# Row normalisation of a projection stage moved between engines: ScalarE with a per-row scale and shift in place of VectorE's subtract and multiply

## The chip, the cores and the metric

The kernel runs as one program on one core of a Trainium2 chip. The metric is the device time of one execution in microseconds (us). The engines are named as in the profile: PE is TensorE, which multiplies matrices (PEld its weight loads), DVE is VectorE, ACT is ScalarE, POOL is GpSimd, and SP issues transfers. Each engine works through its own list of instructions, and semaphores alone order one engine against another. SBUF is the on-chip memory, with 128 partitions; PSUM holds PE's results.

## The reference

Sixteen sequences of 257 tokens (a class token and 256 others) with 256 channels go through five parts. The part that matters here is the head of the second attention layer: each row is normalised over its 256 channels, projected to queries, keys and values, and queries and keys are rotated by position. Cut to this:

```
def _layernorm(x, axis=-1, eps=1e-05):
    m = jnp.mean(x, axis=axis, keepdims=True)
    v = jnp.var(x, axis=axis, keepdims=True)
    return (x - m) / jnp.sqrt(v + eps)
...
    h = _L0_tok_ref(x, ...)                       # token mixing
    h = jnp.concatenate([cls_tok, h], axis=1)
    h = h + _L0_attn_ref(_layernorm(h), ...)      # a recurrence over positions
    h = h + _L0_ffn_ref(_layernorm(h), ...)       # a mixture of experts
    h = h + _L1_attn_ref(_layernorm(h), W_Q, W_K, W_V, W_O)
    h = h + _L1_ffn_ref(_layernorm(h), ...)       # a quantised gated layer
```

## The kernel before

The program is a row of stages, each a block of its own that all engines enter and leave together: the tokenizer, the recurrence, routing, the experts, `queries_keys_values` (called the projection stage here; its tiles carry the prefix `pj_`), attention, and the last feed-forward layer. The residual `H` stays in SBUF as 34 tiles of 128 rows by 256 channels.

The projection stage handles the tiles in 17 pairs, `k` = 0 to 16, which are the 16 sequences and the class rows. The work on one pair, with the engine and the line of the profile:

- `moments`: DVE takes the mean and variance of each row into `mv` (`bn_stats` L1572, `bn_aggr` L1575).
- `root`: POOL makes `rstd` from the variance, an addition of epsilon (L1470) and a power of -0.5 (L1471).
- `normalise`: DVE writes `xp = (H - mean) * rstd`, one `tensor_scalar` for each of the two tiles (L1583).
- `turn_x`: PE transposes `xp` into `ps_xT` (four transposes, L1498), and `copy_x` on ACT copies it to `xT` (L1539).
- the projection proper: PE multiplies `xT` by the weights into `ps_qk` and `ps_v` (L1512). These are two halves, one for each tile, of six matmuls, which the trace lists as twelve rows.
- `rotate`: DVE multiplies `ps_qk` by cosines and sines into `straight` and `crossed` (L1596, L1597, L1599, two of each), and `add` on POOL sums the two into `qkv` (L1475, 128 x 1024). ACT copies the values out of `ps_v` (L1545).

No scheduler moves anything: the order on each engine is the order in which the code is written. A turn `k` of the loop holds, on DVE, `normalise(k+2)`, `moments(k+3)`, `rotate(k)`; on PE, `turn_x(k+1)` and the projection of `k`; on ACT, `copy_x(k+1)` and, once the projection is done, the copy of the values; on POOL, `root(k+3)` and `add(k)`. The tiles `xp`, `mv`, `rstd`, `straight`, `crossed` and `ps_xT` exist once, `xT`, `ps_qk` and `ps_v` twice. So `normalise(k)` waits until the transposes of `k-1` have read `xp`, `rotate` waits for the previous `add`, and `turn_x(k)` waits for `copy_x(k-1)`.

The recurrence stage further up normalises its own rows in the other way already, with the tiles `rec_shift`, `rec_rstd` and `rec_xn`. Its `root` has four POOL instructions (L519 to L522), and ACT applies scale and shift (L633).

Of the kernel before, what the change touches and what calls it, by code (L numbers as in the profile page):

```python
# [6 lines left out]
P = 128  # L7
# [24 lines left out]
ALU = mybir.AluOpType  # L32
ACT = mybir.ActivationFunctionType
# [1344 lines left out]
def queries_keys_values(nc, H, qkv, class_keys, vcls, args):  # L1378
# [5 lines left out]
    with ExitStack() as stack:  # L1384
        m = Memory(nc, stack, "pj_")
# [4 lines left out]
        mhalf = m.sb("mhalf", [P, 2])  # L1390
        eps = m.sb("eps", [P, 2])
        stats = m.sb("stats", [P, 2, 6])
        mv = m.sb("mv", [P, 2, 2])
        rstd = m.sb("rstd", [P, 2])
        xp = m.sb("xp", [P, 2, D])
        xT = [m.sb(f"xT{b}", [P, 2, 2 * P]) for b in range(2)]
        straight = m.sb("straight", [P, 2, 2 * D])
# [9 lines left out]
        consts = m.sem("consts")  # L1407
# [3 lines left out]
        rstd_done = m.sem("rstd_done")  # L1411
        xp_done = m.sem("xp_done")
        xT_done = m.sem("xT_done")
# [12 lines left out]
        def by_pair(x):  # L1426
            return x.rearrange("p (q e t) j -> p q e t j", e=2, t=2)
# [4 lines left out]
        def exists(k, last=PAIRS - 1):  # L1432
            return not isinstance(k, int) or k <= last

        def all_turns(engine, turn):

            pairs = (PAIRS - 3) // 2
            with engine.Fori(0, pairs) as i:
                turn(2 * i, 0)
                turn(2 * i + 1, 1)  # L1440
            for k in range(2 * pairs, PAIRS):
                turn(k, k % 2)
# [12 lines left out]
        @block.gpsimd  # L1455
        def _(pool):
            pool.sem_inc(added, 1)
            nc.gpsimd.memset(mhalf[:, :], -0.5).then_inc(consts, 1)
            nc.gpsimd.memset(eps[:, :], EPS).then_inc(consts, 1)
            nc.gpsimd.memset(ident[:, :], 0.0).then_inc(consts, 1)  # L1460
            pool.wait_ge(consts, 3)
            nc.gpsimd.affine_select(out=ident[:, :], in_=ident[:, :], compare_op=ALU.not_equal, fill=1.0,
                                    base=0, pattern=[[-1, P]], channel_multiplier=1).then_inc(ident_done, 1)
            nc.gpsimd.memset(kpad[:, :, :, :, :], 0.0).then_inc(zeroed, 1)
            steps = Steps(pool, m.sem("pool_rstd"), 1)

            def root(k):
                steps.round(k)
                pool.wait_ge(var_done, k + 1)
                steps.then_wait(nc.gpsimd.tensor_tensor(rstd[:, :], mv[:, :, 1], eps[:, :], ALU.add))  # L1470
                nc.gpsimd.tensor_tensor(rstd[:, :], rstd[:, :], mhalf[:, :], ALU.pow).then_inc(rstd_done, 1)  # L1471

            def add(k):
                pool.wait_ge(turned, k + 3)
                nc.gpsimd.tensor_tensor(qkv[:, bass.ds(2 * k, 2), 0:2 * D], straight[:, :, :], crossed[:, :, :],  # L1475
                                        ALU.add).then_inc(added, 1)

            root(0)
            root(1)
            root(2)  # L1480
            with pool.Fori(0, PAIRS - 3) as k:
                root(k + 3)
                add(k)
            add(PAIRS - 3)
            add(PAIRS - 2)
# [45 lines left out]
        @block.scalar  # L1531
        def _(act):
            act.sem_inc(v_copied, 2)

            def copy_x(k, b):
                act.wait_ge(xT_done, k + 1)
                if not isinstance(k, int) or k >= 2:
                    act.wait_ge(p_done, k - 1)
                nc.scalar.activation(xT[b][:, :, :], ps_xT[:, :, :], ACT.Copy).then_inc(xT_copied, 1)  # L1539

            def turn(k, b):
                if exists(k + 1):
                    copy_x(k + 1, 1 - b)
                act.wait_ge(p_done, k + 1)
                nc.scalar.activation(qkv[:, bass.ds(2 * k, 2), 2 * D:3 * D], ps_v[b][:, :, :], ACT.Copy)\  # L1545
                    .then_inc(v_copied, 1)

            copy_x(0, 0)
            all_turns(act, turn)

            keys = by_pair(ps_qk[0][:, 0, 1, :].rearrange("p (h j) -> p h j", h=AH))
            act.wait_ge(zeroed, 1)
            for slot in (0, 2):
                for t in range(2):
                    last = nc.scalar.activation(kpad[:, :, t, :, slot * DH:(slot + 1) * DH].bitcast(F32R),
                                                keys[:, :, :, t, :], ACT.Copy)
            last.then_inc(high_done, 1)
            act.wait_ge(kT_done, 1)
            nc.scalar.activation(class_keys[:, :, :], ps_kT[:, :, 0:NB], ACT.Copy).then_inc(keys_done, 1)
            act.wait_ge(cls_turned, 1)  # L1560
            nc.scalar.activation(qkv[:, CLS:NT, 0:P], ps_xT[:, :, 0:P], ACT.Copy)

        @block.vector
        def _(dve):
# [3 lines left out]

            def moments(k):
                stat_steps.round(k)  # L1570
                for s in range(2):
                    last = nc.vector.bn_stats(stats[:, s, :], H[:, bass.ds(2 * k + s, 1), :])  # L1572
                stat_steps.then_wait(last, (consts_in, 3 * 16))
                for s in range(2):
                    last = nc.vector.bn_aggr(mv[:, s, :], stats[:, s, :])  # L1575
                last.then_inc(var_done, 1)

            def normalise(k):
                dve.wait_ge(rstd_done, k + 1)
                if not isinstance(k, int) or k > 0:  # L1580
                    dve.wait_ge(xT_done, k)
                for s in range(2):
                    last = nc.vector.tensor_scalar(xp[:, s, :], H[:, bass.ds(2 * k + s, 1), :],  # L1583
                                                   mv[:, s, 0:1], rstd[:, s:s + 1], ALU.subtract, ALU.mult)
                last.then_inc(xp_done, 1)

            def rotate(k, b):

# [12 lines left out]
                last.then_inc(turned, 1)  # L1601

            def turn(k, b):
                if exists(k + 2):
                    normalise(k + 2)
                if exists(k + 3):
                    moments(k + 3)
                if exists(k + 1):
                    rotate(k, b)

            for k in range(2):
                moments(k)
                normalise(k)
            moments(2)
            all_turns(dve, turn)

            dve.wait_ge(high_done, 1)
            keys = by_pair(ps_qk[0][:, 0, 1, :].rearrange("p (h j) -> p h j", h=AH))
            for t in range(2):
                last = nc.vector.tensor_tensor(kpad[:, :, t, :, DH:2 * DH], keys[:, :, :, t, :],  # L1620
                                               kpad[:, :, t, :, 0:DH], ALU.subtract)
# [819 lines left out]
```

## Time and profile before

| | |
|---|---|
| median of 3 runs | 2728.01 us (2725.67 to 2730.44) |
| profiled execution, its own time | 2725.32 us |
| span of the profiled execution | 2723.4 us |
| mean granted clock of PE, of full speed | 0.922 |
| PE busy over the span | 2267.0 us (83%) |
| DVE busy over the span | 1854.5 us (68%) |
| ACT busy over the span | 967.5 us (36%) |
| POOL busy over the span | 889.9 us (33%) |

The span runs from the first to the last instruction; the execution's own time is 1.9 us longer. The shares are averages over stages with different limits, so they say little about one stage. The projection stage lies between 1811 and 1932 us of the span.

### The profile page before, as it was taken

The numbers are of one execution on the slowest core, as the hardware profiler recorded it, in microseconds if no ns is written. First come the engines' busy times: TensorE is split into PE (matmuls) and PEld (weight loads), VectorE is DVE, ScalarE is ACT, GpSimd is POOL, SyncE is SP. The second block draws the span as 40 slices with busy tenths as digits, with TensorE's granted clock in tenths as the row PEclk, the third lists the DMA queues.
The fourth block names the chain that finished last, engine by engine and source line by source line (L and its number), as shares of the span: only waits on it lengthen the run. The fifth ranks groups of instructions, "written<-read, shape, count | busy, mean of one in ns | idle before, by whom it ended". The sixth has DMA issues, their size and how long they took to land. (4 is left out here: it accounts for less than half of the span.)

```text
span 2723.4 us, 38435 instructions
## 1 busy us (share of the span) xinstructions
PE 2267.0 (83%) x11782; PEld 1788.6 (66%) x11782; DVE 1854.5 (68%) x3991; ACT 967.5 (36%) x2529; POOL 889.9 (33%) x1455
## 2 busy tenths in 40 slices
PE   7966888886669999999999999869789899656665
PEld 4645776765558888888888888757566666423333
DVE  4856999994535555555555554769589888778887
ACT  1113333333213323332322323211267667444444
POOL 2447888862450000000000000645544444111121
PEclk9988999995789999999999999979799999878887
DMA  2113000001142333233554552310000000100000
GB/s 62 54 37 153 0 0 0 0 0 41 58 157 101 136 116 132 100 128 117 190 183 160 188 184 106 90 51 0 3 7 4 6 6 4 55 8 13 13 13 14
DMA packets 60007, 183.40 MB, mean 67 GB/s; under 512 B 8782, under 2 KB 47247, under 8 KB 53408
## 3 DMA queue, kind: packets, MB, share of 16 engines
q1 hardware_dynamic: 42784, 155.18, 15.9%
q0 software_dynamic: 6272, 16.85, 2.0%
q10 hardware_dynamic: 10880, 10.49, 1.1%
q8 instruction: 37, 0.61, 0.1%
q14 instruction: 34, 0.28, 0.0%
HBM read 148.85 MB, written 33.64 MB: 67 GB/s over the span
## 5 line engine op out<-in xcount | busy, mean ns | idle before, releaser
L1235 PE MATMUL ex_ps_up<-ex_xT,ex_wt 128*128 128x256 f32 x2560 | 573.1, 380 | 11.4 <-DMA ex_b<-experts_b_dram 11.3
L1235 PEld LDWEIGHTS ex_ps_up<-ex_xT,ex_wt 128*128 128x128 f32 x2560 | 482.3, 190 | 82.5 <-issue 18.0
L1207 POOL DMA_INDIRECT ex_routed<-ys_dram,place x66 | 65.5, 993 | 936.3 <-DMA ys_dram<-ex_yrow 916.5
L1323 DVE SCALAR_TENSOR_TENSOR ex_gl<-ex_ps_up,ex_wt,ex_x 128x256 f32<-128x256 f32 x320 | 140.1, 479 | 262.1 <-ACT ex_x L1276 262.1
L1235 PE MATMUL ex_ps_up<-ex_xT,shared_w 128*128 128x256 f32 x1088 | 246.2, 384 | 4.1 <-DVE ex_glc L1327 3.5
L1276 ACT ACTIVATE ex_x<-ex_ps_up,ex_wt 128x256 f32<-128x256 f32 x320 | 134.1, 470 | 274.1 <-PE ex_ps_up L1235 274.1
L1235 PEld LDWEIGHTS ex_ps_up<-ex_xT,shared_w 128*128 128x128 f32 x1088 | 208.2, 193 | 33.4 <-issue 4.6
L1281 ACT ACTIVATE ex_th<-ex_glc 128x256 f32<-128x256 f32 x228 | 95.0, 416 | 360.8 <-DVE ex_glc L1327 360.8
L527 POOL TENSOR_TENSOR rec_nrm<-rec_ss,rec_half 128x65 f32<-128x65 f32 x16 | 176.8, 11048 | 15.3 <-DVE rec_ss L717 15.3
L587 PE MATMUL rec_ps_sk<-rec_T,rec_ident 128*128 128x264 f32 (+1 forms) x480 | 130.0, 432 | 51.3 <-DVE rec_T L733 51.1
L1330 DVE SCALAR_TENSOR_TENSOR ex_gate<-ex_th,ex_glc 128x256 f32<-128x256 f32 x228 | 97.1, 426 | 110.0 <-ACT ex_th L1281 110.0
L1738 POOL CAST at_pad<-qkv 128x64 fp32r (+1 forms) x512 | 98.2, 236 | 180.2 <-PE at_ps_n L1785 180.1
L587 PEld LDWEIGHTS rec_ps_sk<-rec_T,rec_ident 128*128 128x128 f32 x480 | 100.5, 215 | 80.7 <-DVE rec_T L733 63.3
L1245 PE MATMUL ex_ps_y<-ex_wt,ex_hT 128*128 128x256 f32 x640 | 146.9, 383 | 5.1 <-DVE ex_hT L1332 5.1
L1323 DVE SCALAR_TENSOR_TENSOR ex_gl<-ex_ps_up,shared_w,ex_x 128x256 f32<-128x256 f32 x136 | 59.5, 479 | 126.2 <-ACT ex_x L1276 126.2
L1245 PEld LDWEIGHTS ex_ps_y<-ex_wt,ex_hT 128*128 128x128 f32 x640 | 119.7, 190 | 28.8 <-DVE ex_hT L1332 12.8
L1942 DVE COPY at_pT<-at_ps_t 128x768 f32<-128x768 f32 x128 | 121.3, 947 | 4.0 <-PE at_ps_t L1813 4.0
L1897 ACT ACTIVATE at_pr<-at_ps_s,at_nmx 128x257 f32<-128x257 f32 x256 | 121.4, 474 | 0.0
L587 PE MATMUL rec_ps_sq<-rec_Tq,rec_ident 128*128 128x256 f32 (+1 forms) x512 | 117.1, 383 | 2.3 <-ACT rec_th L662 2.3
L1813 PE MATMUL at_ps_t<-at_ident,at_pr 128*128 128x128 f32 x768 | 110.7, 281 | 6.7 <-ACT at_pr L1897 5.0
L1895 ACT ACTIVATE at_pr<-at_ps_s,at_nmx 128x129 f32<-128x129 f32 x256 | 94.0, 367 | 56.4 <-DVE at_nmx L1936 55.9
L587 PEld LDWEIGHTS rec_ps_sq<-rec_Tq,rec_ident 128*128 128x128 f32 x512 | 96.3, 190 | 16.5 <-DVE rec_Tq L758 2.6
(283 smaller groups left out, 4684.8 us busy)
## 6 DMA issues: line engine op xcount, KB each, us to landing
ex_wt<-experts_dram SPq DMA_DIRECT2D x40, 2568.0 KB, 9.4
xs_dram<-rec_zero_rows SPq DMA_DIRECT2D x10, 1024.0 KB, 12.2
ex_xrow<-xs_dram SPq DMA_DIRECT2D x40, 256.0 KB, 3.0
ys_dram<-ex_yrow ACTq DMA_DIRECT2D x40, 256.0 KB, 3.1
ex_b<-experts_b_dram SPq DMA_DIRECT2D x41, 128.0 KB, 3.1
tok_xa<-tok_x_dram SPq DMA_DIRECT2D x16, 260.0 KB
tok_xr<-tok_xr_dram SPq DMA_DIRECT2D x16, 256.0 KB, 2.8
out_dram<-ff_res SPq DMA_DIRECT2D x32, 128.0 KB, 1.7
```

Source lines behind the costliest of these rows:

```text
L527: nc.gpsimd.tensor_tensor(nrm[:, :], ss[:, :], half[:, :], ALU.pow).then_inc(nrm_done, 1)
L587: last = nc.tensor.matmul(out[:, 0:(hi - lo) * BW], ident[:, :], product[:, j, lo:hi, :].rearrange("p u i -> p (u i)"), start=j == 0, stop ...
L1235: last = nc.tensor.matmul(ps_up[h % 2][:, w, k, :], w13[t.w][:, c, w, k, h * P:(h + 1) * P], xT[t.b][:, c, :], start=c == 0, stop=c == 1)
L1245: last = nc.tensor.matmul(ps_y[:, s, :], hT[t.b][:, h, s * P:(s + 1) * P], w2[t.w][:, h, :], start=h == 0, stop=h == CH - 1)
L1276: last = nc.scalar.activation(x3[:, k, :], ps_up[h % 2][:, 1, k, :], ACT.Identity, bias=b13[t.w][:, h, 1, k:k + 1])
L1281: nc.scalar.activation(th[:, :], glc[:, 0, :], ACT.Tanh, scale=1.702).then_inc(th_done, 1)
L1323: last = nc.vector.scalar_tensor_tensor(gl[:, k, :], ps_up[h % 2][:, 0, k, :], b13[t.w][:, h, 0, k:k + 1], x3[:, k, :], ALU.add, ALU.mult)
L1330: tail_steps.then_wait(nc.vector.scalar_tensor_tensor(gate[:, :], th[:, :], 1.0, glc[:, 0, :], ALU.add, ALU.mult))
L1738: last = nc.gpsimd.tensor_copy(to[:, a, :, :, slot * DH:(slot + 1) * DH].bitcast(F32R), x[a])
L1813: last = nc.tensor.transpose(ps_t[:, hh, c * P:(c + 1) * P], pr[r % 2][:, hh, col:col + P], ident[:, :])
L1897: last = nc.scalar.activation(pr[r % 2][:, hh, B_KEYS], ps_s[r % 2][:, hh, B_KEYS], ACT.Exp, bias=nmx[:, r % 2, hh, 1:2], scale=QK, accum_ ...
L1942: nc.vector.tensor_copy(pT[r % 2][:, :, :], ps_t[:, :, 0:3 * P]).then_inc(pT_copied, 1)
```

## The change

`normalise` moves from DVE to ACT and becomes `xp = H * rstd + shift`, one ACTIVATE for each tile with a per-row scale and a per-row bias. POOL's `root` makes `shift = -mean * rstd` with two more multiplications, and waits until ACT has read the previous `rstd` and `shift`. `moments(k)` on DVE now waits until `root(k-1)` has read `mv`. The stage's opening runs three `moments` on DVE, and ACT's list opens with `normalise(0)`, `copy_x(0)`, `normalise(1)`.

```diff
@@ queries_keys_values
+        minus = m.sb("minus", [P, 2])
+        shift = m.sb("shift", [P, 2])
...
+            nc.gpsimd.memset(minus[:, :], -1.0).then_inc(consts, 1)
+            pool.wait_ge(consts, 4)
...
             def root(k):
                 steps.round(k)
                 pool.wait_ge(var_done, k + 1)
+                if not isinstance(k, int) or k > 0:
+                    pool.wait_ge(xp_done, k)
+                nc.gpsimd.tensor_tensor(shift[:, :], mv[:, :, 0], minus[:, :], ALU.mult)
                 steps.then_wait(nc.gpsimd.tensor_tensor(rstd[:, :], mv[:, :, 1], eps[:, :], ALU.add))
-                nc.gpsimd.tensor_tensor(rstd[:, :], rstd[:, :], mhalf[:, :], ALU.pow).then_inc(rstd_done, 1)
+                steps.then_wait(nc.gpsimd.tensor_tensor(rstd[:, :], rstd[:, :], mhalf[:, :], ALU.pow))
+                nc.gpsimd.tensor_tensor(shift[:, :], shift[:, :], rstd[:, :], ALU.mult).then_inc(rstd_done, 1)
...
@@ block.scalar
+            def normalise(k):
+                act.wait_ge(rstd_done, k + 1)
+                if not isinstance(k, int) or k > 0:
+                    act.wait_ge(xT_done, k)
+                for s in range(2):
+                    last = nc.scalar.activation(xp[:, s, :], H[:, bass.ds(2 * k + s, 1), :].rearrange("p o d -> p (o d)"),
+                                                ACT.Identity, bias=shift[:, s:s + 1], scale=rstd[:, s:s + 1])
+                last.then_inc(xp_done, 1)
+
             def turn(k, b):
                 if exists(k + 1):
                     copy_x(k + 1, 1 - b)
+                if exists(k + 2):
+                    normalise(k + 2)
                 act.wait_ge(p_done, k + 1)
...
+            normalise(0)
             copy_x(0, 0)
+            normalise(1)
...
@@ block.vector
             def moments(k):
                 stat_steps.round(k)
+                if not isinstance(k, int) or k > 0:
+                    dve.wait_ge(rstd_done, k)
...
-            def normalise(k):
-                dve.wait_ge(rstd_done, k + 1)
-                if not isinstance(k, int) or k > 0:
-                    dve.wait_ge(xT_done, k)
-                for s in range(2):
-                    last = nc.vector.tensor_scalar(xp[:, s, :], H[:, bass.ds(2 * k + s, 1), :],
-                                                   mv[:, s, 0:1], rstd[:, s:s + 1], ALU.subtract, ALU.mult)
-                last.then_inc(xp_done, 1)
...
             def turn(k, b):
-                if exists(k + 2):
-                    normalise(k + 2)
                 if exists(k + 3):
                     moments(k + 3)
                 if exists(k + 1):
                     rotate(k, b)
 
-            for k in range(2):
+            for k in range(3):
                 moments(k)
-                normalise(k)
-            moments(2)
             all_turns(dve, turn)
```

What this makes of the lists is shown at three places. The first is DVE's loop body, its first half (an even turn), before the change. REGISTER_ALU and ISA rows work out addresses and counts.

```order
957 L1581 REGISTER_ALU
958 L1583 ISA
959 L1583 TENSOR_SCALAR pj_xp<-H,pj_mv,pj_rstd 128x256
960 L1583 ISA
961 L1583 TENSOR_SCALAR pj_xp<-H,pj_mv,pj_rstd 128x256
962 L1572 ISA
963 L1572 BN_STATS pj_stats<-H 128x6
964 L1572 ISA
965 L1572 BN_STATS pj_stats<-H 128x6
966 L54 REGISTER_ALU
967 L1575 BN_AGGR pj_mv<-pj_stats 128x2 x2
```

The same place after the change, with the first instruction of `rotate` behind it:

```order
955 L1594 ISA
956 L1594 BN_STATS pj_stats<-H 128x6
957 L1594 ISA
958 L1594 BN_STATS pj_stats<-H 128x6
959 L54 REGISTER_ALU
960 L1597 BN_AGGR pj_mv<-pj_stats 128x2 x2
961 L1602 REGISTER_ALU
962 L1609 TENSOR_TENSOR pj_straight<-pj_ps_qk,pj_cos 128x512
```

The two `TENSOR_SCALAR` are gone, so that `moments` comes straight behind the previous turn's `rotate`.

The second place is ACT's loop body, the same half, before the change:

```order
477 L1539 ACTIVATE pj_xT<-pj_ps_xT 128x512
478 L1544 REGISTER_ALU
479 L1545 ISA
480 L1545 ACTIVATE qkv<-pj_ps_v 128x2x256
481 L1536 REGISTER_ALU
```

And after it:

```order
479 L1546 ACTIVATE pj_xT<-pj_ps_xT 128x512
480 L1549 REGISTER_ALU
481 L1553 ISA
482 L1553 ACTIVATE pj_xp<-H,pj_shift,pj_rstd 128x256
483 L1553 ISA
484 L1553 ACTIVATE pj_xp<-H,pj_shift,pj_rstd 128x256
485 L1562 REGISTER_ALU
486 L1563 ISA
487 L1563 ACTIVATE qkv<-pj_ps_v 128x2x256
```

The normalisation stands between the copy of the transposes and the copy of the values, which waits for the projection.

The third place is POOL's loop body, which is one turn, before the change:

```order
157 L1470 TENSOR_TENSOR pj_rstd<-pj_mv,pj_eps 128x2
158 L1471 TENSOR_TENSOR pj_rstd<-pj_rstd,pj_mhalf 128x2
159 L1474 REGISTER_ALU
160 L1475 ISA
161 L1475 TENSOR_TENSOR qkv<-pj_straight,pj_crossed 128x2x512
```

And after it:

```order
165 L1475 TENSOR_TENSOR pj_shift<-pj_mv,pj_minus 128x2
166 L1476 TENSOR_TENSOR pj_rstd<-pj_mv,pj_eps 128x2
167 L56 ISA
168 L1477 TENSOR_TENSOR pj_rstd<-pj_rstd,pj_mhalf 128x2
169 L56 REGISTER_ALU
170 L1478 TENSOR_TENSOR pj_shift<-pj_shift,pj_rstd 128x2
171 L1482 ISA
172 L1482 TENSOR_TENSOR qkv<-pj_straight,pj_crossed 128x2x512
```

`root` has grown from two instructions to four, ahead of the large addition. PE's and SP's lists are as they were.

## Rows read from the trace of the kernel before

**Rows 1.** Timeline of one turn: start us, duration us, engine, instruction [idle before <-releaser]

```profile
1902.04 2.77 DVE L1583 TENSOR_SCALAR pj_xp<-H,pj_mv,pj_rstd 128x256 f32 x2
1902.32 2.35 POOL L1475 TENSOR_TENSOR qkv<-pj_straight,pj_crossed 128x1024 f32 x1 [1.64 <-DVE pj_crossed L1599]
...
1904.73 0.74 DVE L1572 BATCH_NORM_STATS2 pj_stats<-H 128x6 f32 x2
1904.87 0.66 PE L1498 MATMUL pj_ps_xT<-pj_ident,pj_xp 128*128 128x128 f32 x4 [0.28 <-DVE pj_xp L1583]
...
1905.36 1.89 PE L1512 MATMUL pj_ps_qk<-pj_w,pj_xT 128*128 128x256 f32 x8
...
1905.78 0.69 DVE L1596 TENSOR_TENSOR pj_straight<-pj_ps_qk,pj_cos 128x512 f32<-128x512 f32 x1
...
1908.31 2.77 DVE L1583 TENSOR_SCALAR pj_xp<-H,pj_mv,pj_rstd 128x256 f32 x2
```

**Rows 2.** Busy time of each engine over thirteen steady turns

```profile
core 0: us, PE busy (x) PEld busy (x) DVE busy (x) ACT busy (x) POOL busy (x), PEclk, DMA share, GB/s
1836.90:1917.83 80.93, 75.89 (x367) 63.43 (x366) 79.59 (x156) 15.80 (x27) 42.16 (x39) 1.00 0.00 0
```

**Rows 3.** Waits, same thirteen turns: us in total, times, longest

```profile
PE pj_ps_xT L1498 <- DVE pj_xp L1583: 5.0, 13, 0.5
```

**Rows 4.** The line of the normalisation: duration ns min/median/max

```profile
L1583 DVE TENSOR_SCALAR pj_xp<-H,pj_mv,pj_rstd x34: 403/412/2480, 1818.6 to 1914.8; 128x256 f32 x28, 128x256 f32<-128x256 f32 x6
```

**Rows 5.** Timeline of PE: starts of halves and transposes

```profile
1828.16 1.89 PE L1512 MATMUL pj_ps_qk<-pj_w,pj_xT 128*128 128x256 f32 x8
...
1830.76 0.60 PE L1498 MATMUL pj_ps_xT<-pj_ident,pj_xp 128*128 128x128 f32 x4
...
1831.19 1.89 PE L1512 MATMUL pj_ps_qk<-pj_w,pj_xT 128*128 128x256 f32 x8
...
1836.90 1.89 PE L1512 MATMUL pj_ps_qk<-pj_w,pj_xT 128*128 128x256 f32 x8
...
1917.83 1.89 PE L1512 MATMUL pj_ps_qk<-pj_w,pj_xT 128*128 128x256 f32 x8
```

**Rows 6.** Timeline of the stage's opening

```profile
1817.27 0.25 DVE L1575 BATCH_NORM_AGGREGATE pj_mv<-pj_stats 128x2 f32<-128x6 f32 x2
...
1818.64 0.74 DVE L1583 TENSOR_SCALAR pj_xp<-H,pj_mv,pj_rstd 128x256 f32<-128x256 f32 x2 [1.12 <-POOL pj_rstd L1471]
...
1821.47 0.74 DVE L1583 TENSOR_SCALAR pj_xp<-H,pj_mv,pj_rstd 128x256 f32<-128x256 f32 x2 [1.08 <-POOL pj_rstd L1471]
...
1823.25 3.62 PE L1512 MATMUL pj_ps_qk<-pj_w,pj_xT 128*128 128x256 f32 x8
```

**Rows 7.** Timeline of the recurrence's opening, where ACT normalises

```profile
190.11 1.09 ACT L633 ACTIVATE rec_xn<-H,rec_shift,rec_rstd 128x256 f32<-128x256 f32 x2 [17.25 <-POOL rec_shift L522]
190.96 0.25 DVE L711 BATCH_NORM_AGGREGATE rec_mv<-rec_stats 128x2 f32<-128x6 f32 x2
...
191.34 0.20 POOL L519 TENSOR_TENSOR rec_shift<-rec_mv,rec_minus 128x2 f32<-128x2 f32 x1 [1.27 <-DVE rec_mv L711]
...
192.54 0.19 POOL L522 TENSOR_TENSOR rec_shift<-rec_shift,rec_rstd 128x2 f32<-128x2 f32 x1
...
192.96 1.08 ACT L633 ACTIVATE rec_xn<-H,rec_shift,rec_rstd 128x256 f32<-128x256 f32 x2
```

**Rows 8.** Timeline of the recurrence: DVE's moments beside a large POOL addition

```profile
340.21 3.15 POOL L536 TENSOR_TENSOR H<-H,rec_o 128x512 f32 x1 [0.19 <-POOL rec_o L534]
342.16 0.74 DVE L708 BATCH_NORM_STATS2 rec_stats<-H 128x6 f32 x2
```

**Rows 9.** Timeline of the recurrence: small POOL instructions beside large DVE products

```profile
318.87 2.26 DVE L758 TENSOR_TENSOR rec_Tq<-rec_S,rec_kvq 128x2048 f32<-128x2048 f32 x1
319.03 2.15 POOL L519 TENSOR_TENSOR rec_shift<-rec_mv,rec_minus 128x2 f32<-128x2 f32 x1 [1.05 <-DVE rec_mv L711]
321.04 2.28 DVE L733 TENSOR_TENSOR rec_T<-rec_S,rec_kn 128x2048 f32<-128x2048 f32 x1
321.14 2.24 POOL L520 TENSOR_TENSOR rec_rstd<-rec_mv,rec_eps 128x2 f32<-128x2 f32 x1
```

**Rows 10.** Busy time and granted clock (PEclk, 1.00 is full speed) in the opening

```profile
1826.00:1828.00 2.00, 2.00 (x7) 1.55 (x6) 0.49 (x3) 0.00 (x0) 0.89 (x2) 0.51 0.00 0
```

More of the change, by code:

```diff
@@ L1460, in _ @@
             nc.gpsimd.memset(ident[:, :], 0.0).then_inc(consts, 1)
-            pool.wait_ge(consts, 3)
+            nc.gpsimd.memset(minus[:, :], -1.0).then_inc(consts, 1)
+            pool.wait_ge(consts, 4)
             nc.gpsimd.affine_select(out=ident[:, :], in_=ident[:, :], compare_op=ALU.not_equal, fill=1.0,
@@ L1464, in _ @@
             nc.gpsimd.memset(kpad[:, :, :, :, :], 0.0).then_inc(zeroed, 1)
-            steps = Steps(pool, m.sem("pool_rstd"), 1)
+            steps = Steps(pool, m.sem("pool_rstd"), 2)
             def root(k):
```

## The prediction

> **What bounds the kernel now.** The stages follow one another, so what counts is the time from the first to the last projection of this one stage; I read the timeline of a turn first. DVE has no gap in it: `normalise` starts at 1902.04, and the next turn's at 1908.31, 6.27 us later, with the other DVE work packed between [rows 1]. The busy times of thirteen turns say the same: DVE works 79.59 of 80.93 us, PE 75.89, POOL 42.16 and ACT 15.80 [rows 2]. The view of waits names what PE's 5.0 idle microseconds waited for: DVE's `xp`, once in every turn [rows 3]. So DVE bounds the stage, with PE close behind it.
>
> The reader should see why DVE is full. The two `tensor_scalar` of a turn take 2.77 us together [rows 1], where in the opening the same two take 0.74 us [rows 6]. By its line, one lasts 412 ns at the median and 2480 ns at most [rows 4]. In every steady turn POOL's large addition, 2.35 us long, runs at that moment, and DVE's pair ends only just after it (1902.32 + 2.35 = 1904.67, against 1904.73 for the next DVE instruction) [rows 1]. Some 2.03 us of each turn are therefore a wait behind POOL, filed as busy time.
>
> **The change part by part.**
>
> *Removed from DVE.* From `normalise` to the following `moments` it is 1904.73 - 1902.04 = 2.69 us [rows 1]. Without them DVE's turn is 6.27 - 2.69 = 3.58 us. This cannot all be gained, since PE is next. What PE needs for a turn without waiting is read where it did not wait: one half of a projection takes 1830.76 - 1828.16 = 2.60 us, the transposes 1831.19 - 1830.76 = 0.43 us, so a turn takes 2 x 2.60 + 0.43 = 5.63 us [rows 5]. Before, thirteen turns took 1917.83 - 1836.90 = 80.93 us, or 6.225 each [rows 5]. The gain is 0.595 a turn, 7.7 us over thirteen. The turn ahead of them took 1836.90 - 1831.19 = 5.71 and gives 0.1 more. The turns before and after these had PE at full work already. Sum here: 7.8 us. A lower bound is the idle time that the view of waits gives, 5.0 us [rows 3]; it is lower because a waiting PE also loses the overlap of one instruction's end with the next one's start. I take 7.8, since it comes from start to start.
>
> *Added to ACT.* Two ACTIVATEs with a scale and a shift per row take 1.09 us in the recurrence, on the same shape [rows 7]. ACT was busy 15.80 / 13 = 1.2 us a turn [rows 2], and comes to 2.3 of 5.63. Its place matters more. `normalise(k+2)` waits for the transposes of `k+1`, which open PE's turn `k`, and stands behind `copy_x(k+1)`. It should be finished some 2.3 us into that turn (0.5 for the transposes, 0.7 for the copy, which by ACT's 27 instructions in 15.80 us takes 0.59 and something to start, and 1.1), and is wanted at 5.6. That margin of 3.3 us hides it. Queued behind it is the copy of the values, which waits for the end of the projection at 5.8 anyway.
>
> *Added to POOL.* `root` goes from two to four instructions. In the recurrence, undisturbed, it takes 192.54 + 0.19 - 191.34 = 1.39 us from first to last [rows 7]. With the addition of 2.35 and the handing over, POOL needs 3.9 of 5.63 us. Counted from the start of PE's turn `k+1`: `rotate(k)` takes 1908.31 - 1905.78 = 2.53 us [rows 1], starts at 0.2, when the last matmul of `k` has ended, and ends at 2.7; `add(k)` ends at 5.15 with 0.1 for the handing over, `root(k+4)` runs until 6.6, which is 1.0 into the following turn, and `add(k+1)` is due there at 2.7. The margin is 1.7 us. What is queued behind `root` is `add`, and behind that the next `rotate`, with 0.6 us more of margin.
>
> *The new waits.* `moments(k)` waits for `root(k-1)`, finished 1.0 us into a turn, and starts at 2.7: free. `root(k)` waits for `normalise(k-1)`, finished at 2.3 in its turn, and starts at 5.15: free.
>
> *Moved beside POOL's addition.* `moments` now comes right behind `rotate`, at the very moment of the addition, where `normalise` stood. Below, it costs nothing: in the recurrence two `bn_stats` took 0.74 us in the middle of a POOL addition of 3.15 us [rows 8]. Above, the first of them inherits the stall of 2.03 us, and DVE's turn is 3.58 + 2.03 = 5.61 us. I take the lower end, as it is the same instruction on the same tile; but even the upper one is within PE's 5.63. The Trainium skill ("SBUF — State Buffer", section "Who interferes with whom") has a rule for it: fp32 `tensor_scalar` from SBUF to SBUF can take the port pair that DVE shares with GpSimd, as an exclusive lock, while a DVE instruction with one SBUF input outside those modes does not contend. The rows agree on both instructions; by the rule the sum is the same 7.8, and if it were wrong for `bn_stats` PE would still be the bound. The page also says that whichever starts first keeps the lock; the rows have DVE start 0.28 us first and lose.
>
> *The opening.* Here everything is on the path, and the change costs. From the end of the first variance (1817.27 + 0.25) to `normalise` it was 1818.64 - 1817.52 = 1.12 us [rows 6]. With four instructions in `root` it is, from the variance's end (190.96 + 0.25) to the last of them (192.54 + 0.19), 192.73 - 191.21 = 1.52 us and the step to ACT, some 0.03 [rows 7]: 0.43 later. ACT takes 1.09 for 0.74, another 0.35. The second pair follows the first by 1821.47 - 1818.64 = 2.83 before and 192.96 - 190.11 = 2.85 in the recurrence [rows 6, 7], so it adds nothing. The first projection, at 1823.25 before, comes 0.8 us later. The ends of this are 0, if the clock hides it, and 0.8 with a clock step on top: PE ran at half speed (0.51 of 2.4 GHz, hence 1.2) until about 1828 [rows 10], and its first eight rows took 3.62 us against 1.89 at full speed [rows 5, 6]. If the rise to 2.4 GHz comes so late that eight more rows run slow, 3.62 - 1.89 = 1.7 us are lost; if it comes no later than before, half of the 0.8 is given back.
>
> *The end* of the stage hangs on the last projection and ACT's small copies behind it, which do not change. Attention and the last layer start from there and move as a whole.
>
> *Sum.* 7.8 - 0.8 = 7.0 us. The profiled execution, 2725.3 us of its own time (span 2723.4 and 1.9 around it), would come to 2718.3. The median of the three runs is 2.7 above the profiled one, so it goes to 2728.0 - 7.0 = 2721.0 us.
>
> **The rivals.**
>
> *PE does not reach 5.63 (part of the gain is missing).* The 0.43 for the transposes rests on a single undisturbed place, outside the loop's branch back. If each turn keeps 0.2 us of start cost, which the waits of before covered, the gain is 13 x 0.395 + 0.1 - 0.8 = 4.4 us: 2723.6. With the lower bound from the waits and a late clock step it is 5.0 - 0.8 - 1.7 = 2.5: 2725.5. Against it stands that the early turns show PE's rows start to start without a gap.
>
> *Nothing is gained, since the stall moves on.* `bn_stats` waits for the addition longer than `tensor_scalar` did, for instance with both of its pair, or `bn_aggr` too. DVE's turn would have to grow from 5.61 to over 6.2 before the gain is gone; with 0.3 us more the gain is 13 x 0.3 - 0.8 = 3.1 us, so 2724.9. Rows 8 speak against it.
>
> *Slower: POOL becomes the bound.* The small instructions of `root` can be held up beside DVE. In the recurrence two of them took 2.15 and 2.24 us, exactly as long as DVE's products of 2.26 and 2.28 beside them, instead of 0.20 [rows 9]. With two such hold-ups `root` takes 1.39 + 4.0 = 5.4 us, POOL's turn 5.4 + 2.35 + 0.15 = 7.9 us, and the kernel 14 x (7.9 - 6.2) = 24 us more and 0.8 for the opening: 2753. It decides from a `root` of 3.7 us on (6.2 - 2.5). What speaks against it: there, both of DVE's inputs lie in SBUF, while the products of `rotate`, which run beside `root` here, read one input from PSUM, and `root` waits with nothing else beside it.
>
> *The change does not do what it says.* POOL's and ACT's rows show that `normalise` leaves DVE; nothing else moves. I give this no share.
>
> **How the numbers follow.** The forecast with PE as the bound near 5.63 us and a gain of about 7: 0.70. Part of the gain missing: 0.17. The stall that moves on: 0.08. POOL as the bound: 0.05, of which nearly all is slower. The likeliest case's time is 2721.0. The range reaches down to 7.8 + 1.7 for a clock step in favour and about 1.5 us of scatter between runs (2717.0), and up to the low end of the missing-gain case, 2725.5. A difference of 0.2%, 5.5 us, is about what a measurement of this kernel can tell from no change. A gain of 7.0 is only 1.5 us above this, so that a clock step or the scatter carries a part of the first case (0.05 to 0.1) below it, and the second and third cases lie below it: faster 0.64, same 0.31, slower 0.05.
>
> **What would show it.** The profile after should have: starts of `turn_x` 5.6 to 5.7 us apart, PE busy without waits for `xp`; DVE idle for some 2 us a turn, waiting for the projection; `bn_stats` at 0.41 us beside POOL's addition; ACT's pair 1.1 us, over 3 us before PE asks for it; `root` 1.4 us; the first projection 0.8 us later after the first variance. The prediction is wrong if PE still waits for something in each turn (ACT's `xp` or DVE's `rotate`), or if the clock in this stage or in attention is granted otherwise than before.

## The result and the profile after

The changed kernel takes 2720.25 us, the median of 9 runs (2714.37 to 2722.30), against 2728.01 us of the kernel before on the same chip (9 runs, 2725.36 to 2733.11). The ratio on record is 0.9969, with a 95% interval of 0.9958 to 0.9979 (the quotient of the two medians is 0.9972). A later comparison on another chip gave 0.9975 (0.9965 to 0.9985).

The first view of the profile after is the timeline around one steady turn, the place of [rows 1]. PE's two rows of transposes mark the turn.

```profile
1862.28 0.60 PE L1505 MATMUL pj_ps_xT<-pj_ident,pj_xp 128*128 128x128 f32 x4
...
1863.09 0.59 ACT L1546 ACTIVATE pj_xT<-pj_ps_xT 128x512 f32<-128x512 f32 x1
...
1863.56 1.08 ACT L1553 ACTIVATE pj_xp<-H,pj_shift,pj_rstd 128x256 f32 x2
...
1865.01 0.74 DVE L1594 BATCH_NORM_STATS2 pj_stats<-H 128x6 f32 x2
...
1865.29 2.35 POOL L1482 TENSOR_TENSOR qkv<-pj_straight,pj_crossed 128x1024 f32 x1 [1.91 <-DVE pj_crossed L1612]
...
1867.60 0.20 POOL L1475 TENSOR_TENSOR pj_shift<-pj_mv,pj_minus 128x2 f32<-128x2 f32 x1
...
1867.90 0.60 PE L1505 MATMUL pj_ps_xT<-pj_ident,pj_xp 128*128 128x128 f32 x4
...
1868.10 0.69 DVE L1609 TENSOR_TENSOR pj_straight<-pj_ps_qk,pj_cos 128x512 f32<-128x512 f32 x1 [2.00 <-PE pj_ps_v L1519]
```

The turn takes 1867.90 - 1862.28 = 5.62 us, and PE has no bracket with a wait any more. ACT's pair is finished at 1864.64, 3.26 us before PE begins the next transposes. DVE's `bn_stats` pair takes 0.74 us, though POOL's addition of 2.35 us starts in the middle of it. DVE now waits 2.00 us a turn for PE: the engine that set the pace follows.

The busy times over the same thirteen turns (the view of [rows 2]) say it in one line:

```profile
core 0: us, PE busy (x) PEld busy (x) DVE busy (x) ACT busy (x) POOL busy (x), PEclk, DMA share, GB/s
1840.24:1913.29 73.05, 73.05 (x367) 64.36 (x365) 44.83 (x127) 26.85 (x53) 45.52 (x63) 1.00 0.00 0
```

Thirteen turns took 80.93 us before and take 73.05 now, 7.88 less. PE is busy all of it. DVE went from 79.59 to 44.83 us. Of the 34.8 us between them, 26.4 are the wait behind POOL that was filed as work (13 x 2.03).

The opening of the stage, in the timeline, answers to [rows 6]:

```profile
1820.33 0.25 DVE L1597 BATCH_NORM_AGGREGATE pj_mv<-pj_stats 128x2 f32<-128x6 f32 x2
...
1822.12 1.09 ACT L1553 ACTIVATE pj_xp<-H,pj_shift,pj_rstd 128x256 f32<-128x256 f32 x2 [17.57 <-POOL pj_shift L1478]
...
1824.99 1.09 ACT L1553 ACTIVATE pj_xp<-H,pj_shift,pj_rstd 128x256 f32<-128x256 f32 x2
...
1827.12 3.62 PE L1519 MATMUL pj_ps_qk<-pj_w,pj_xT 128*128 128x256 f32 x8
```

From the end of the first variance to the first projection it is 1827.12 - 1820.58 = 6.54 us; before it was 1823.25 - 1817.52 = 5.73 us. The opening costs 0.81 us more.

The whole stage is read between its first transfer and the end of ACT's last copy: 1927.93 - 1814.67 = 113.26 us after, from these rows of the timeline,

```profile
1814.67 0.39 SPq L1450 DMA_DIRECT2D pj_w<-att_w_dram  x1
...
1927.55 0.38 ACT L1581 ACTIVATE qkv<-pj_ps_xT 128x256 f32<-128x256 f32 x1
```

and 120.45 us before, from the same two rows of its timeline (the transfer at 1811.58, the end at 1932.03). The stage gained 7.19 us. The spans of the two profiled executions differ by less, 2723.4 - 2718.3 = 5.1 us. The stage began 3.09 us later in the second, and what lies behind it took 1.0 us less (2718.3 - 1927.93 = 790.4 us against 2723.4 - 1932.03 = 791.4). Nothing ahead of it or behind it was changed. In the fourteen profiled executions of this study the stage's first transfer lay anywhere between 1809.48 and 1817.45 us, so a single span cannot tell an effect of this size; the stage's own length can.

### The profile page after: what moved, and what is told of

Its sections match the earlier page's. It is cut to its first block and busy times, and to the rows that moved or that the text cites. A ratio compares the mean times of both kernels' runs of the same rounds, so it can differ in the third digit from the quotient of the medians.

```text
span 2718.3 us, 38511 instructions
## 1 busy us (share of the span) xinstructions
PE 2260.6 (83%) x11765; PEld 1789.7 (66%) x11782; DVE 1813.6 (67%) x3957; ACT 982.6 (36%) x2563; POOL 892.1 (33%) x1490
```

## The experiments

The main theory is this. DVE bounded the turns, and not by its work: its `tensor_scalar` pair stood beside POOL's addition and waited some 2 us behind it. The change took that pair away, and PE became the bound. The rivals are that DVE simply had too much work in any form, that PE gained from having `xp` early, and that the new chains over ACT and POOL are near a bound of their own. In the table, "stage" runs from the end of the first variance to the start of ACT's last copy, and "turns" are the distances of PE's transposes in steady state. The runs were made on several chips, and the kernel before ran beside each of them with a median between 2723.92 and 2731.01 us. So the ratios, on record for runs on the same chip, compare the rows, and the times do not. They can differ from the quotient of the medians by up to 0.0007.

| kernel | turns, us | stage, us | time, us | ratio to before (95%) |
|---|---|---|---|---|
| before | 6.12 and 6.35 | 114.13 | 2728.01 | |
| the change | 5.62 | 106.97 | 2720.25 | 0.9969 (0.9958 to 0.9979) |
| e1, other form on DVE | 5.62 | 106.43 | 2715.43 | 0.9959 (0.9943 to 0.9974) |
| e2, moments first | 6.03 and 5.67 | 109.20 | 2717.46 | 0.9967 (0.9958 to 0.9977) |
| e3, both normalise | 5.62, then 6.24 | 112.32 | 2722.09 | 0.9982 (0.9972 to 0.9991) |
| e4, ACT plus 6 copies | 5.62 | 106.97 | 2721.26, one run | |
| e5, ACT plus 14 copies | 6.64 | 120.99 | 2736.69, one run | |
| e8, POOL plus 4 powers | 6.23 and 6.40 | 118.45 | 2733.69, one run | |
| e9, between halves | 6.89 | 120.80 | 2737.68 | 1.0025 (1.0015 to 1.0034) |

**e1: the same work on DVE in another form.** The base is the kernel before.

```diff
+        ps_one = m.ps("ps_one", [P, 2, D])
...
+            nc.vector.memset(ps_one[:, :, :], 1.0).then_inc(ones_done, 1)
...
                 for s in range(2):
-                    last = nc.vector.tensor_scalar(xp[:, s, :], H[:, bass.ds(2 * k + s, 1), :],
-                                                   mv[:, s, 0:1], rstd[:, s:s + 1], ALU.subtract, ALU.mult)
+                    last = nc.vector.scalar_tensor_tensor(xp[:, s, :], H[:, bass.ds(2 * k + s, 1), :].rearrange("p o d -> p (o d)"),
+                                                          mv[:, s, 0:1], ps_one[:, s, :], ALU.subtract, ALU.mult)
```

`ps_one` is a tile of ones in PSUM. The kernel leaves out the factor `rstd`, so it is a probe of the time and no candidate.

> The kernel before, with one thing changed: DVE still normalises in the old place, but as (H - mean) times a tile of ones that lies in PSUM, instead of by two per-row values; the factor rstd is left out of the result, though DVE still waits for it. Work and order on DVE stay, only the form of the instruction changes. Theory (the gain came from ending DVE's wait behind POOL's addition): with a single SBUF input the pair takes about 0.75 us where it took 2.77, POOL's addition beside it still 2.35; PE becomes the bound at 5.62 us a turn, and as the opening is not lengthened the stage, from the end of the first variance to ACT's last copy, takes 106.2 us (114.1 before, 107.0 with the change); time about 2720. Rival (DVE had too much work, whatever form it has, or any SBUF instruction of DVE waits behind POOL): the pair stays near 2.8 us, turns stay at 6.2, stage 114, time 2728.

The timeline of a turn, where the pair stands beside the addition exactly as in [rows 1]:

```profile
1869.59 0.86 DVE L1587 SCALAR_TENSOR_TENSOR pj_xp<-H,pj_mv,pj_ps_one 128x256 f32<-128x256 f32 x2
...
1869.87 2.36 POOL L1477 TENSOR_TENSOR qkv<-pj_straight,pj_crossed 128x1024 f32 x1 [2.33 <-DVE pj_crossed L1603]
...
1870.37 0.74 DVE L1576 BATCH_NORM_STATS2 pj_stats<-H 128x6 f32 x2
```

Its place and the 0.28 us between the two starts are as before, and the pair takes 0.86 us where it took 2.77. By its line, none of the 34 instructions was longer than 479 ns. Turns fall to 5.62. The amount of DVE's work was not the trouble; the form of one instruction beside POOL was. The Trainium skill ("SBUF — State Buffer", section "Who interferes with whom") says that fp32 `tensor_scalar` can take a port pair shared with GpSimd and that an instruction with one SBUF input outside such modes does not; by that rule these are the two sides of it, and the trace agrees.

**e2: the old work in another order.** Base: the kernel before, with `mv`, `rstd` and `stats` doubled.

```diff
             def turn(k, b):
+                if exists(k + 3):
+                    moments(k + 3, 1 - b)
                 if exists(k + 2):
-                    normalise(k + 2)
-                if exists(k + 3):
-                    moments(k + 3)
+                    normalise(k + 2, b)
                 if exists(k + 1):
                     rotate(k, b)
```

> The kernel before, with DVE's order changed to moments(k+3), normalise(k+2), rotate(k), and mv, rstd and stats doubled for it. The result is the reference's; DVE does all its old work with the old instructions. Theory: moments has one SBUF input and runs beside POOL's addition at 0.74 us, so that the part of the addition that normalise then waits for is shorter by about 1.1 us: the pair takes about 1.7 us instead of 2.77, DVE's turn 5.2 to 5.4, PE bounds at 5.62 to 5.7, the stage takes 106.2 to 107.5, time about 2720. Rival (the amount of DVE work counts, not the overlap): nothing changes, stage 114, time 2728. A second rival: xp now comes so late in the turn that PE waits for it, turns of 5.8 to 6.0 us.

```profile
1867.57 0.74 DVE L1574 BATCH_NORM_STATS2 pj_stats<-H 128x6 f32 x2
1867.85 2.42 POOL L1475 TENSOR_TENSOR qkv<-pj_straight,pj_crossed 128x1024 f32 x1 [2.63 <-DVE pj_crossed L1601]
...
1868.58 2.16 DVE L1585 TENSOR_SCALAR pj_xp<-H,pj_mv,pj_rstd 128x256 f32 x2
...
1870.88 0.65 PE L1500 MATMUL pj_ps_xT<-pj_ident,pj_xp 128*128 128x128 f32 x4 [0.25 <-DVE pj_xp L1585]
```

`moments` ran beside the addition at full speed, and the pair still ended just after it (1867.85 + 2.42 = 1870.27, the pair at 1870.74). Part of the wait was filled with work, as the theory has it. But the pair took 2.04 to 2.16 us and not 1.7. Here it is the first of the two that is held until the addition is over, and the second follows it (the last section has the rows); before, the first was already past. And `xp` came so late that PE waited for it in every second turn. This is the second rival of the expectation: turns of 5.85 on average.

**e3: ACT normalises, and DVE does so too.** Base: the change.

```diff
+            def again(k):
+                dve.wait_ge(rstd_done, k + 1)
+                for s in range(2):
+                    nc.vector.tensor_scalar(spare[:, s, :], H[:, bass.ds(2 * k + s, 1), :],
+                                            mv[:, s, 0:1], rstd[:, s:s + 1], ALU.subtract, ALU.mult)
             def turn(k, b):
                 if exists(k + 3):
+                    again(k + 2)
                     moments(k + 3)
```

> The changed kernel, and in each turn DVE normalises the pair as well, in its old place and with its old instructions, into a tile that nobody reads. ACT's result is used as in the change. Theory: DVE's pair waits behind POOL's addition again (2.7 us), DVE's turn is back at 6.2 and bounds the stage, though xp is ready early: stage 107.0 + 13 x 0.6 = 114.8, time about 2728. Rival (the change helped because PE gets xp earlier, from an engine with time to spare): stage stays at 107, time 2720.

```profile
1888.19 1.09 ACT L1554 ACTIVATE pj_xp<-H,pj_shift,pj_rstd 128x256 f32 x2 [3.76 <-POOL pj_shift L1479]
...
1888.91 2.78 DVE L1620 TENSOR_SCALAR pj_spare<-H,pj_mv,pj_rstd 128x256 f32 x2
1889.19 2.35 POOL L1483 TENSOR_TENSOR qkv<-pj_straight,pj_crossed 128x1024 f32 x1 [1.13 <-DVE pj_crossed L1613]
1889.34 0.66 PE L1506 MATMUL pj_ps_xT<-pj_ident,pj_xp 128*128 128x128 f32 x4 [0.36 <-ACT pj_xp L1554]
```

A pair whose result nobody reads brings 2.78 us and turns of 6.24 back. The chain shows how: DVE delays `moments`, POOL's `root` waits for them, ACT for `root` (3.76), PE for ACT. So it is not enough for `xp` to come from a free engine. The stage, however, was 2.5 us shorter than expected. The list of turn distances is 5.62 four times, 5.68 once, and only then 6.2. The chain over ACT has over 3 us in hand, and a loss of 0.62 a turn needs five turns to use them up. The rate was right; the sum had left out the reserve.

**e4 and e5: how much ACT has in hand.** Base: the change, with copies on ACT ahead of `normalise`, six in e4 (shown) and fourteen in e5.

```diff
                 if exists(k + 2):
+                    for n in range(6):
+                        nc.scalar.activation(spare[:, n, :], w[:, 0, 0:D], ACT.Copy)
                     normalise(k + 2)
```

> The changed kernel with six copies of 128 x 256 on ACT ahead of normalise in every turn, written to a tile that nobody reads: by the step of 0.5 us or less between such instructions some 2 to 2.9 us more. Theory (ACT's xp has 3.1 to 3.3 us in hand): turns stay at 5.62, PE does not wait for xp, stage about 107 with perhaps 1 to 3 us more in the opening turns. Rival (the ACT chain is what bounds the turn now): turns grow by the 2 us or more, stage 135.

> The changed kernel with fourteen copies of 128 x 256 on ACT ahead of normalise in every turn, into a tile that nobody reads, some 4.7 us or more. This is beyond the 3.1 to 3.3 us that xp has in hand. Theory: PE waits for ACT's xp in each turn; turns of 2.4 + 4.7 + 0.15 = 7.2 us, stage about 107 + 14 x 1.6 = 129. If turns stay at 5.62, the margin was larger than the timeline shows.

Six copies took 1.94 us, and neither turns nor stage moved. Fourteen put the pair off by some 4.3 us, and turns were 6.64 on average. The waits of e5 over 48 us name the cause:

```profile
PE pj_ps_xT L1506 <- ACT pj_xp L1554: 5.6, 7, 0.8
PEld pj_ps_xT L1506 <- ACT pj_xp L1554: 4.7, 4, 1.2
```

The bound moved by 1.02 us for 4.3 us of work, so the reserve was about 3.3 us, as the timeline of the change shows (3.26). I had expected turns of 7.2, with copies that were too dear and too little overlap.

**e8: how much POOL has in hand.** Base: the change, with four more powers of 128 x 2 at the head of `root`, their results unused.

> The changed kernel with four more powers of 128 x 2 on POOL at the head of root, results unused, 0.7 us each. Theory (POOL has 1.7 us in hand per turn): root grows from 1.4 to about 4.1 us, POOL's turn to 2.35 + 4.1 + 0.2 = 6.65, so that POOL bounds the stage; turns of 6.6 us, stage about 107 + 14 x 1.0 = 121, which would be slower than the kernel before. It prices the rival in which root is held up. If turns stay at 5.62, POOL's margin was larger.

```profile
1896.62 2.69 POOL L1477 TENSOR_TENSOR pj_extra<-pj_mv,pj_mhalf 128x2 f32<-128x2 f32 x4
1896.77 0.69 DVE L1612 TENSOR_TENSOR pj_straight<-pj_ps_qk,pj_cos 128x512 f32<-128x512 f32 x1 [1.16 <-POOL qkv L1485]
...
1900.62 2.35 POOL L1485 TENSOR_TENSOR qkv<-pj_straight,pj_crossed 128x1024 f32 x1
```

POOL has hardly any idle time left and bounds the turns at 6.31 on average. The single run took 2733.69 us, more than all nine runs of the kernel before on its chip (2725.42 to 2729.39). Most of that is not the turns, which are only 0.08 us longer than the 6.23 of before. It is the opening: the first projection starts 11.62 us after the first variance (6.54 in the change, 5.73 before), since there the powers stand on the path. So the mechanism of the slower rival exists. By an estimate from these turns, a `root` loses against the change from about 3.4 us on (1.4 and the 2.0 in hand), and against the kernel before from about 4.0; the change's `root` stays at 1.4.

**e6, e7: the opening.** In the kernel before and in the change DVE's first `moments` wait 5.8 to 5.9 us for weights and tables that they do not read. e6 is the change without that wait, e7 is e2 without it.

```diff
-            dve.wait_ge(consts_in, 3 * 16)
...
-                stat_steps.then_wait(last, (consts_in, 3 * 16))
+                stat_steps.then_wait(last, None if isinstance(k, int) and k < 3 else (consts_in, 3 * 16))
```

The wait now stands ahead of the loop, on DVE and on PE.

> The changed kernel, but in the opening DVE's first three moments and PE's first transposes no longer wait for the weights and rotation tables to land (they do not read them); the wait stands ahead of the loop. Result as the reference's. Theory: in the opening all is on the path, so the 5.8 us that DVE waited for the tables shrink; the first projection comes 8 to 8.5 us after the stage's first transfer is issued, where it was 12.45, the later turns stay at 5.62; about 4 us gained on the change, 2716, ratio to before 0.9955. Rival (the opening is bound by the weights' arrival for the first projection): less than 1 us gained, 2720.

> The kernel before with DVE's order moments, normalise, rotate (mv, rstd, stats doubled) and the early opening of the previous kernel together; ACT has no part in normalising. Result as the reference's. Theory: turns near 5.62 as with the change, an opening that is 0.8 us shorter than the previous kernel's: about 2715, ratio 0.9952. Rival: xp comes late in each turn, 13 x 0.1 to 0.3 us lost, which makes it equal to or up to 3 us slower than the previous kernel.

In e6 the first projection starts 8.16 us after the first transfer (12.45 in the change), the stage takes 108.97 us from there (113.26), and the time is 2715.92 us, ratio 0.9951 (0.9937 to 0.9964). e7 has the shorter opening (7.23 us) but the late `xp` of e2: stage 109.85, 2717.62 us, ratio 0.9964 (0.9950 to 0.9978). It went as its rival had it.

**e9, e10, e12: the pair moved to where POOL adds nothing.** Base: the kernel before. e10 and e12 have the early opening as well, and e12 doubles `straight` and `crossed`. e11 is the changed kernel again.

```diff
             def turn(k, b):
-                if exists(k + 2):
-                    normalise(k + 2)
+                if exists(k + 1):
+                    rotate(k, b, [0])
                 if exists(k + 3):
-                    moments(k + 3)
+                    normalise(k + 3)
+                if exists(k + 4):
+                    moments(k + 4)
                 if exists(k + 1):
-                    rotate(k, b)
+                    rotate(k, b, [1])
```

Not shown: only the first half of `rotate` waits and only the second signals, and the opening and POOL's `root` run one pair further ahead.

> The kernel before, with DVE's turn reordered so that its tensor_scalar pair never meets POOL's addition: first half of rotate(k), normalise(k+3), moments(k+4), second half of rotate(k). Result as the reference's; DVE keeps all its instructions in their old form, ACT takes no part. Theory (what cost time was the overlap alone): the pair takes 0.74 us again, DVE's turn comes to 4.3 us, PE bounds at 5.62, xp is ready over 3 us early, and the opening keeps its old length: stage from the first variance 106.2 to 106.5 us (107.0 with the change, 114.1 before), time about 2719, ratio 0.997. Rival (DVE cannot hold this work beside PE): turns over 5.8, stage over 109.

> The previous kernel with the early opening: DVE's first moments and normalisations and PE's first transposes do not wait for the weights and tables. Result as the reference's. Theory: both gains add; stage from its first transfer to ACT's last copy 108.2 us (113.3 with the change, 109.0 with the change and the early opening), time about 2715, ratio 0.9955. Rival: the first projection then waits for the weights to land, and nothing is gained over the change with the early opening.

> The changed kernel once more, on the same chip as the two before it, so that they can be compared: ratio to before 0.997, stage 113.3 us from its first transfer. A difference of the reordered kernel's time to it of 0.5 us is too small to be told by the times and is read from the traces.

e9 was slower than the kernel before, 2737.68 us. Its timeline:

```profile
1882.65 2.35 POOL L1475 TENSOR_TENSOR qkv<-pj_straight,pj_crossed 128x1024 f32 x1 [0.38 <-DVE pj_crossed L1602]
1885.10 0.69 DVE L1599 TENSOR_TENSOR pj_straight<-pj_ps_qk,pj_cos 128x512 f32<-128x512 f32 x1 [2.64 <-POOL qkv L1475]
...
1886.37 0.73 DVE L1585 TENSOR_SCALAR pj_xp<-H,pj_mv,pj_rstd 128x256 f32 x2
...
1889.54 2.34 POOL L1475 TENSOR_TENSOR qkv<-pj_straight,pj_crossed 128x1024 f32 x1 [0.38 <-DVE pj_crossed L1602]
```

The pair takes 0.73 us, as the theory says for a place without the addition. But DVE now waits 2.64 us for POOL in the open. `rotate` has grown from 2.5 to 4.2 us by the work inside it, the addition starts only when it is finished, and with one `straight` and one `crossed` the next `rotate` waits for the addition: 1889.54 - 1882.65 = 6.89 us. I had counted DVE's work and not this ring. e10 has the same ring: turns of 6.89, 2732.14 us, ratio 1.0005 (0.9996 to 1.0014). e11 repeated the change at 2723.30 us on that chip, ratio 0.9975 (0.9965 to 0.9985), stage 112.98 us from its first transfer.

> The reordered kernel with the early opening once more (rotate's first half, normalise, moments, rotate's second half on DVE), now with straight and crossed doubled, so that a rotate need not wait for the addition before it. Result as the reference's. Theory: the 6.89 us turns of the reordered kernels were one ring, rotate with 1.7 us of other work inside it (4.3) plus POOL's addition (2.35) plus the handing over (0.24), closed by the single straight and crossed; opened by the second copy, PE bounds again at 5.62, the stage takes 108.2 us from its first transfer, time about 12 us under the kernel before, ratio 0.9955. Rival: the addition, now running into the next rotate, meets the tensor_scalar pair and holds it; turns then stay above 6.

```profile
1861.24 2.36 POOL L1475 TENSOR_TENSOR qkv<-pj_straight,pj_crossed 128x1024 f32 x1 [0.38 <-DVE pj_crossed L1601]
...
1862.42 0.69 DVE L1598 TENSOR_TENSOR pj_straight<-pj_ps_qk,pj_cos 128x512 f32<-128x512 f32 x1 [1.37 <-PE pj_ps_v L1514]
...
1863.69 0.73 DVE L1584 TENSOR_SCALAR pj_xp<-H,pj_mv,pj_rstd 128x256 f32 x2
```

With the second copy `rotate` starts while POOL still adds, DVE waits for PE alone, and turns are 5.62. POOL's addition ends at 1863.60, 0.09 us before the pair. The stage takes 106.71 us from its first transfer (113.26 in the change, 120.45 before), 1.5 less than expected. Some of this is the clock, which the expectation had left out: the distance from the second to the third transposes, in which PE's granted clock rises, was 7.07 us (7.07 in e10 and 7.03 in e7 too), and 7.96 in the change. The time is 2711.42 us against 2723.92 of before, ratio 0.9955 (0.9941 to 0.9968). By the stage's length it is the best version; by ratio it equals e6, whose interval overlaps with it, and both beat the kernel before clearly.

## Why the prediction was right

It gave 2721.0 us; the median is 2720.25, 7.8 us under before, where 7.0 was forecast. By its own steps:

- *Bound and cause.* DVE's pair was filed as 2.77 us of work, of which 2.03 were a wait. e1 shows it from one side (same place, another form: 0.86 us), e9 and e12 from the other (same instructions, a place without the addition: 0.73 us). One reading of the prediction was wrong, that DVE starts first and loses; the instruction that waits starts after the addition, as the last section shows. The sum did not rest on it.
- *The next bound.* 5.63 us a turn was read from one undisturbed place; the change has fourteen turns in a row of 5.61 or 5.62. The gain of thirteen turns was put at 7.7 and is 7.88. The case that part of the gain would be missing fell.
- *ACT's margin.* Put at 3.3 us; the timeline has 3.26, and e4 and e5 bracket it.
- *POOL's margin.* Put at 1.7 us, with 0.6 behind it. `root` measured 1.4 us, as in the recurrence, and none of its instructions was held up beside `rotate` (the small multiplication that opens it took 201 ns at most). e8 used 2.69 us, of which some 0.7 a turn came through (6.31 against 5.62), so 2.0 were in hand. That is between 1.7 and 2.3. The slower rival needs the hold-ups that this stage does not have.
- *`moments` beside the addition.* The lower end, no stall, was taken, and 0.74 us was measured.
- *The opening.* Put at 0.8 us, measured 0.81.
- *The clock, and some luck.* The sum put the clock at nothing, and the prediction named a clock granted otherwise in this stage as a sign against it. It was granted otherwise at both ends. PE's clock came back to full speed (1.00, 2.4 GHz) some 4.7 us after the start of the first projection before, and 3.8 us after it in the change, by the rows below; PE worked without a gap from that start on in both.

The columns are those of [rows 2]; the granted clock is the third number from the end. Before, the first row has the rise and the other two the end of the stage:

```profile
1827.50:1828.00 0.50, 0.50 (x3) 0.39 (x2) 0.00 (x0) 0.00 (x0) 0.14 (x1) 0.56 0.00 0
...
1930.00:1931.00 1.00, 0.67 (x6) 0.70 (x7) 0.18 (x1) 0.00 (x0) 0.00 (x0) 1.00 0.02 4
1931.00:1931.65 0.65, 0.61 (x6) 0.38 (x4) 0.00 (x0) 0.22 (x1) 0.00 (x0) 1.00 0.00 0
```

After, the same places:

```profile
1830.50:1831.00 0.50, 0.50 (x3) 0.39 (x2) 0.00 (x0) 0.00 (x0) 0.11 (x1) 0.58 0.00 0
...
1925.70:1926.70 1.00, 0.91 (x8) 0.94 (x9) 0.00 (x0) 0.00 (x0) 0.00 (x0) 0.89 0.00 0
1926.70:1927.55 0.85, 0.81 (x4) 0.41 (x2) 0.00 (x0) 0.28 (x2) 0.00 (x0) 0.50 0.00 0
```

The earlier rise gave 0.44 us back: from the first projection to the one after the third transposes it was 7.94 us before (1823.25 to 1831.19) and 7.50 after (1827.12 to 1834.62). At the end the clock fell to 0.50 (1.2 GHz) while PE was at its last transposes, after a wait of 1.98 us for DVE that both kernels have. From their start to ACT's last copy it was 1.32 us before (1930.33 to 1931.65) and 1.76 after (1925.79 to 1927.55), 0.44 lost. The prediction had the first of these only as a case beside its sum ("half of the 0.8 is given back"), and for the end it said that nothing changes. That the two cancel is luck. From the first variance to the start of ACT's last copy the gain is 7.88 for the thirteen turns, 0.09 for the turn ahead of them, -0.81 for the opening, and +0.44 and -0.44 for the clock: 7.16 us, which is 114.13 - 106.97.

- *The rest.* The median fell 0.8 us more than the sum. The stage by itself gained 7.19 us; where the remaining 0.6 us comes from is not traced. It is small beside the scatter of 8 us in where the stages ahead of it end.

## What to carry to other kernels

Compare an instruction's duration beside another engine's with its duration elsewhere, and where a row sums two instructions, look at each of them alone; a busy share hides a wait that sits inside an instruction. It can be ended without moving work to another engine, by the instruction's form (e1) or its place (e12), but any new place must be checked against every ring of single buffers that it lengthens, not only against the engine's sum of work (e9). An effect of a few microseconds in a program of 2.7 ms is read from the length of its own stage.

## What had not been expected of the hardware

The rows that show `x2` hide which instruction of the pair waits. Taken apart, the turn of [rows 1] reads:

```profile
1902.04 0.41 DVE L1583 TENSOR_SCALAR pj_xp<-H,pj_mv,pj_rstd 128x256 f32 x1
1902.32 2.35 POOL L1475 TENSOR_TENSOR qkv<-pj_straight,pj_crossed 128x1024 f32 x1 [1.64 <-DVE pj_crossed L1599]
1902.36 2.45 DVE L1583 TENSOR_SCALAR pj_xp<-H,pj_mv,pj_rstd 128x256 f32 x1
```

The first `tensor_scalar` starts 0.28 us ahead of POOL's addition and is not held: it takes 0.41 us, as in the opening. The second starts 0.04 us after the addition, and it is the one that waits, until 0.15 us behind the addition's end. That is so in all fourteen turns of the kernel before in which the pair meets the addition, and in those of e3. It also explains the median of 412 ns beside the maximum of 2480 [rows 4]. In e2 the first of the pair starts 0.73 us into the addition:

```profile
1868.58 1.84 DVE L1585 TENSOR_SCALAR pj_xp<-H,pj_mv,pj_rstd 128x256 f32 x1
```

There the first is held, until 0.15 us behind the addition's end (1867.85 + 2.42 = 1870.27), and the second takes 0.40 us.

The prediction took the start of the pair for the start of the instruction that waits, and so had DVE "start 0.28 us first and lose". The Trainium skill ("SBUF — State Buffer", section "Who interferes with whom") has the rule that whichever is issued first keeps the shared ports for its whole length and the other waits. Every held instruction of these traces started after the addition, so the trace agrees. The first `tensor_scalar` is still running for 0.13 us when the addition starts, and the addition takes 2.35 us all the same, as it does in the change with no such instruction beside it; whether it waits unseen for that 0.13 us no run here shows. Where the held instruction came into the middle of it, in e2, the addition itself grew from 2.35 to 2.42 us.
